# The tail of an attention and mixture-of-experts kernel: two tiles weighed earlier, one addition moved to VectorE, three stores moved ahead of a wait

## The chip, the cores and the metric

The kernel runs on one core of one Trainium2 chip. The metric is the device time of one execution in microseconds (us). Before the change three executions took 305.67, 306.22 and 307.02 us; their median, 306.22 us, is the time before.

## What is computed

Four sequences of 1024 tokens with 256 features pass through one layer: a normalisation with scale and shift, attention over four sink keys and the last 128 keys, a gated residual, a second normalisation, and a mixture of 16 experts of which each token takes two, beside a shared expert. Only the last lines bear on the change:

```python
g = jnp.einsum('th,ehm->etm', x, w_gate)
u = jnp.einsum('th,ehm->etm', x, w_up)
eo = jnp.einsum('etm,emh->eth', jax.nn.silu(g) * u, w_down)
routed = jnp.einsum('te,eth->th', route.astype(x.dtype), eo)
...
x = x + gb * _L0_ffn_ref(...)
```

Each token's result is x plus the gate gb times the weighted sum of its two experts' rows.

## The kernel before

The order of work on each engine is written out by hand, and engines meet at semaphores. Tokens are cut into 32 tiles of 128. In the expert stage tokens lie sorted by expert in up to 80 tiles of 128 rows. For each, TensorE multiplies, ScalarE copies the product y into SBUF (`ex_y`), and GpSimd scatters its rows by an indirect DMA (`put`, line 685) into `ys` in device memory, where the two rows of each token end up side by side. 68 expert tiles are written out one by one; a loop does the rest, here one turn of four, and the `y` of the last tile is copied and scattered behind the loop.

Each of the 32 token tiles then goes through these steps, in the order of tiles:

- SyncE loads its rows of `ys`, 256 KB, into a buffer (`load_rows`, line 477). Two tiles share a buffer of a pair. Tiles 10 and 11 lie in `pt_win`, 12 and 13 in `mod_bc`, 14 to 17 in `h_sb`, 18 to 23 in `wmod_sb`, and 24 to 31 in `w_gu`, whose expert weights must no longer be needed.
- ScalarE multiplies the first row by its weight into a PSUM bank (`weigh`, line 923).
- VectorE adds the second row times its weight (`both`, line 1920), then multiplies by the gate (`gated`, line 1925, or for two tiles `gated_pair`, line 1930).
- x is added: by GpSimd (`add_out`, line 690, or `add_pair`, line 695) for tiles 0 to 25, by VectorE (`last_add`, line 1938) for tiles 26 to 31.
- SyncE stores the tile, 128 KB, or a pair, 256 KB (`save`, line 486).

Tiles 0 to 9 pass all steps but the store within the expert stage, and tile 10 all but the addition and the store; this is `HEAD` = 11, `FIRST_PAIR` = 12, `BY_DVE` = 26. The tail is what follows the loop. SyncE's queue there holds, in order: the loads of tiles 14 to 23, the stores of tiles 6 to 10, the waits for the last scatters (`y_out`), for the last token loads and for `both` of tile 11, the loads of tiles 24 to 31, then the stores of tiles 11 to 31. SyncE passes a wait only when it is met, and nothing behind it is issued before. All its transfers are on one DMA queue.

Of the kernel before, what the change touches and what calls it, by code (L numbers as in the profile page):

```python
# [21 lines left out]
UNROLL = 4  # L22


def bass_adaln_attention_moe(nc, x, wq, wk, wv, wo, gate_w, w_gate, w_up, w_down, ws_gate, ws_up,
# [11 lines left out]
    TILES = B * TPB  # L37
    GROUP = 4
# [27 lines left out]
    with ExitStack() as ctx:  # L66
# [199 lines left out]
        PAIR = 2  # L266
# [20 lines left out]
        def weigh_at(t):  # L287
            d, odd = divmod(t - half_loaded(0) - LAG - 2, 2)
            return d if d >= 0 and not odd and d < TILES else None
# [9 lines left out]

        HEAD = sum(weigh_at(t) is not None for t in range(SURE))  # L300
        FIRST_PAIR = HEAD + HEAD % PAIR
        SUM_BANKS = 2, 3, 5

        names = """
# [98 lines left out]
        def _(sp):  # L403
# [74 lines left out]
                             .rearrange("(p n) d -> p n d", n=TOPK)).then_inc(got_sem(p)[0], 16)  # L478

            def save(t, n):  # L480
                if t < BY_DVE:
                    sp.wait_ge(S["out_ready"], t + n)
                else:
                    sp.wait_ge(S["last_ready"], t + n - BY_DVE)
                b, j = divmod(t, TPB)
                sp.dma_start(out[b, j * P:(j + n) * P, :].rearrange("(t p) d -> p t d", p=P),
                             xs[:, t * D:(t + n) * D].rearrange("p (t d) -> p t d", d=D)).then_inc(S["saved"], 16)
# [39 lines left out]
            for d in range(loaded, AHEAD * PAIR):  # L527
                if d % GROUP == 0:
                    half_done(d // GROUP)
                load_rows(d)  # L530
            for t in range(kept, HEAD):
                save(t, 1)
                kept += 1
            for k in range(UNROLL):
                wait_apart(sp, y_out[k], (fours if k < UNROLL - 1 else fours + 1) * 16)
                wait_apart(sp, xt_in[k], sp.snap(fours + OWN_FOURS) * 16)
# [2 lines left out]
            sp.wait_ge(S["both_ready"], HEAD + 1)  # L539
            for d in range(AHEAD * PAIR, TILES):  # L540
                load_rows(d)
            if kept % PAIR:
                save(kept, 1)
                kept += 1
            for t in range(kept, TILES - GROUP, PAIR):
                save(t, PAIR)
            for t in range(TILES - GROUP, TILES):
                save(t, 1)
            sp.wait_ge(S["saved"], 16 * (kept + (TILES - GROUP - kept) // PAIR + GROUP))

        @block.gpsimd
        def _(pool):
# [135 lines left out]
            def add_out(d):  # L688
                pool.wait_ge(S["gated_ready"], d + 1)
                pool.tensor_tensor(xcols(d), xcols(d), got(d, 0), ALU.add).then_inc(S["out_ready"], 1)  # L690
# [28 lines left out]
            wait_apart(pool, ex_y_sb[UNROLL - 1], pool.snap(fours + OWN_FOURS))  # L719
            put(NEXT_COL, UNROLL - 1, y_out[UNROLL - 1])  # L720

            for d in range(sum(weigh_at(t - 2) is not None for t in range(SURE)), FIRST_PAIR):
                add_out(d)
            for d in range(FIRST_PAIR, BY_DVE, PAIR):
                add_pair(d)

# [1 line left out]
        def _(act):  # L728
# [177 lines left out]
            def ex_y(k, n, y):  # L906
                act.wait_ge(ex_y_ps[k], n)
                copy(y_sb[y], bank[6 + k % 2][:, 0:D]).then_inc(ex_y_sb[k], 1)
# [36 lines left out]
            with act.Fori(1, fours) as owned:  # L945
# [3 lines left out]
                for k in range(UNROLL):  # L949
# [2 lines left out]
                    ex_s(k, n)  # L952
                    wait_apart(act, y_out[(k - 1) % UNROLL], owned * 16)
                    ex_y((k - 1) % UNROLL, n if k >= 1 else u, UNROLL + (k - 1) % UNROLL)
            ex_y(UNROLL - 1, act.snap(fours + OWN_FOURS), UNROLL - 1)

            for k in (UNROLL - 2, UNROLL - 1):
                wait_apart(act, ex_ht[k], act.snap(fours + OWN_FOURS))
            for d in range(HEAD, TILES):
                weigh(d)  # L960

        @block.tensor
# [417 lines left out]
        def _(dve):  # L1380
# [537 lines left out]
            def both(d):  # L1918
                dve.wait_ge(S["part_ready"], d + 1)
                v.scalar_tensor_tensor(sum_of(d), got(d, 1), w_tok[:, d + TILES:d + TILES + 1],  # L1920
                                       first_bank(d)[:, 0:D], ALU.mult, ALU.add).then_inc(S["both_ready"], 1)
# [75 lines left out]
            for d in range(FIRST_PAIR, TILES, PAIR):  # L1997
                both(d)
                if d > FIRST_PAIR:
                    gated_pair(d - PAIR)  # L2000
                elif HEAD < FIRST_PAIR:
                    gated(HEAD)
                both(d + 1)
                if d - PAIR >= BY_DVE:
                    last_add(d - PAIR, PAIR)
            for d in range(TILES - PAIR, TILES):
# [31 lines left out]
```

## Time and profile before

| | |
|---|---|
| median of three executions | 306.22 us (305.67 to 307.02) |
| the profiled execution | 307.58 us, of which 305.7 us is the span from the first to the last instruction |
| TensorE, VectorE, ScalarE, GpSimd busy | 86%, 74%, 54%, 65% of the span |
| expert stage ends (the last `y` copied) | about 283.6 us into the span |
| tail, from there to the end of the span | about 22 us |

The profile was taken in another execution than the three, and that one took 1.36 us longer than the median. Times in the text are us from the start of its span. The shares are means over stages with different limits: TensorE has no work after 283.2 us.

### The profile page before, as it was taken

What the parts mean: (1) busy time and instruction counts of PE and PEld (TensorE: products, weight loads), DVE (VectorE), ACT (ScalarE), POOL (GpSimd) and SP (SyncE); (2) the same over time, 40 slices, a digit from 0 to 9 for tenths busy, and PEclk for the clock granted to TensorE, in tenths of its full rate; (3) what the DMA queues carried; (4) which work ended last, traced back from release to release, by engine and by line L of the source; (5) the groups of instructions that cost most, each with busy time, mean ns of one, the idle gap of its engine ahead of it and who ended that gap; (6) DMA issues with size and microseconds to landing.
All of it is one profiled execution on the core that took longest, in us unless ns stands there. A gap on an engine that the chain in (4) does not pass through costs nothing.

```text
span 305.7 us, 5969 instructions
## 1 busy us (share of the span) xinstructions
PE 261.6 (86%) x1665; PEld 207.5 (68%) x1666; DVE 227.5 (74%) x886; ACT 165.0 (54%) x524; POOL 198.8 (65%) x243
## 2 busy tenths in 40 slices
PE   3998999989989999899976999999999999988000
PEld 3364567757866677757744899899999999777000
DVE  0576789898899888997999855644555688885876
ACT  4033762369355764478124566566666777755641
POOL 6711505847877587848764777666666678886860
PEclk9999999999999999999999999999999999999655
DMA  7928709994332233202175965655557889989698
GB/s 256 343 82 325 229 2 282 324 313 144 112 109 94 92 115 122 76 18 93 73 221 186 312 228 152 188 177 178 179 166 213 269 252 270 311 282 324 242 312 310
DMA packets 41436, 60.96 MB, mean 199 GB/s; under 512 B 5092, under 2 KB 29880, under 8 KB 41404
## 3 DMA queue, kind: packets, MB, share of 16 engines
q1 hardware_dynamic: 34312, 40.63, 43.5%
q0 software_dynamic: 6528, 18.36, 16.2%
q10 hardware_dynamic: 564, 1.59, 1.5%
q8 instruction: 14, 0.23, 0.3%
q14 instruction: 18, 0.15, 0.2%
HBM read 34.08 MB, written 26.46 MB: 198 GB/s over the span
## 4 chain that ended last, share of the span: by engine, by line
PE 54%; DVE 23%; DMA 7%; POOL 5%; issue 5%; ACT 2%; SPq 2%; DVEq 0%; POOLq 0%; ACTq 0%
PE bank L1328 15%; PE bank L968 9%; PE bank L1338 8%; PE bank L1167 6%; POOL ys L685 4%; PE bank L1107 3%; PE bank L1133 3%; PE bank L1012 2%; DVE xs L1509 2%; DMA ht<-in_L_attn_x_dram 2%; PE bank L1187 2%; DVE h_sb L1479 2%; DMA ys<-pt_win,row_i 2%; PE bank L982 2%; DMA w_gu<-ys 2%
## 5 line engine op out<-in xcount | busy, mean ns | idle before, releaser
L627 POOL DMA_INDIRECT slots<-h_sb,slot_i x64 | 63.5, 992 | 28.7 <-issue 15.3
L1328 PE MATMUL bank<-ht,v_wide 128*128 128x128 f32 x576 | 76.2, 275 | 1.4 <-DVE xs L1509 1.4
L1328 PEld LDWEIGHTS bank<-ht,v_wide 128*128 128x128 f32 x576 | 70.1, 192 | 1.8 <-DVE xs L1509 1.7
L685 POOL DMA_INDIRECT ys<-pt_win,row_i x36 | 35.5, 987 | 15.8 <-ACT pt_win L729 10.1
L685 POOL DMA_INDIRECT ys<-y_more,row_i x36 | 35.0, 971 | 16.1 <-ACT y_more L729 10.9
L1338 PE MATMUL bank<-w_dn,act_t 128*128 x144 | 43.4, 383 | 1.4 <-DVE act_t L1909 1.4
L1909 DVE TENSOR_TENSOR act_t<-bank,sg 128x128 f32<-128x128 f32 x72 | 20.9, 290 | 31.9 <-ACT sg L917 31.5
L729 ACT ACTIVATE ht<-bank 128x256 f32<-128x256 f32 x104 | 39.6, 380 | 7.5 <-PE bank L968 6.9
L1752 DVE COPY v_wide<-w_gu 128x512 f32 x75 | 35.5, 473 | 4.7 <-issue 4.5
L1167 PE MATMUL bank<-w_route,ht 128*128 128x272 f32 x128 | 35.5, 400 | 2.8 <-DVE act_sb L1495 1.4
L968 PE MATMUL bank<-ident,p_win 128*128 128x128 f32 x198 | 35.6, 275 | 2.5 <-DMA p_win<-slots 1.1
L968 PEld LDWEIGHTS bank<-ident,p_win 128*128 128x128 f32 x198 | 26.0, 141 | 13.8 <-issue 3.7
L917 ACT ACTIVATE sg<-bank 128x128 f32<-128x128 f32 x72 | 19.9, 277 | 27.8 <-PE bank L1328 26.7
L1167 PEld LDWEIGHTS bank<-w_route,ht 128*128 128x128 f32 x128 | 22.7, 190 | 11.0 <-ACT ht L729 4.3
L754 ACT ACTIVATE sg<-bank 128x128 f32<-128x128 f32 x32 | 9.2, 286 | 38.7 <-PE bank L1167 38.7
L729 ACT ACTIVATE pt_win<-bank 128x256 f32<-128x256 f32 (+1 forms) x52 | 23.5, 452 | 10.0 <-PE bank L1338 7.6
L633 POOL TENSOR_TENSOR scaled<-scaled,mod_bc 128x256 f32<-128x256 f32 x28 | 20.7, 749 | 10.5 <-ACT scaled L788 6.1
L1338 PEld LDWEIGHTS bank<-w_dn,act_t 128*128 128x128 f32 x144 | 21.8, 192 | 2.3 <-issue 2.2
L1187 PE MATMUL bank<-wsd_gated,act_t 128*128 128x256 f32 x64 | 20.2, 398 | 0.9 <-ACT act_t L729 0.3
L772 ACT ACTIVATE p_win<-bank,less_max 128x128 f32<-128x128 f32 x64 | 18.3, 373 | 3.3 <-DVE less_max L1424 3.3
L622 POOL TENSOR_TENSOR rstd<-veps,minus_half 128x1 f32<-128x1 f32 (+3 forms) x13 | 10.3, 794 | 14.1 <-DVE veps L1464 14.0
L729 ACT ACTIVATE y_more<-bank 128x256 f32<-128x256 f32 x36 | 13.8, 383 | 6.6 <-PE bank L1338 6.6
(275 smaller groups left out, 512.3 us busy)
## 6 DMA issues: line engine op xcount, KB each, us to landing
p_win<-slots SPq DMA_DIRECT2D x67, 136.0 KB
slots<-pads SPq DMA_DIRECT2D x28, 136.0 KB
xs<-in_L_attn_x_dram SPq DMA_DIRECT2D x3, 1024.0 KB
wmod_sb<-ys SPq DMA_DIRECT2D x12, 256.0 KB, 5.0
mod_bc<-mod_rows_out SPq DMA_DIRECT2D x4, 512.0 KB, 6.0
w_dn<-in_L_ffn_w_down_dram SPq DMA_DIRECT2D x1, 2048.0 KB, 9.1
h_sb<-ys SPq DMA_DIRECT2D x8, 256.0 KB, 3.7
out_dram<-xs SPq DMA_DIRECT2D x16, 128.0 KB
```

The source lines that it names most:

```text
L627: pool.indirect_dma_start(out=slots, out_offset=bass.IndirectOffsetOnAxis(ap=slot_i[:, k, j:j + 1], axis=0), in_=h_sb[:, j, :], in_offset= ...
L633: pool.tensor_tensor(scaled[:, j, :], scaled[:, j, :], mbc(b, CB), ALU.mult).then_inc(S["x_scaled"], 1)
L685: pool.indirect_dma_start(out=ys, out_offset=bass.IndirectOffsetOnAxis(ap=row_i[:, col:col + 1], axis=0), in_=y_sb[y], in_offset=None).the ...
L729: copy = lambda o, i: act.activation(o, i, ACT.Copy)
L917: act.activation(sg[:, k, :], bank[2 + k % 2][:, 0:P], ACT.Silu).then_inc(ex_silu[k], 1)
L968: return nc.tensor.transpose(o, i, ident[0:n, 0:n])
L1167: last = mm(bank[1][:, 0:NR], ht[:, (j - 1) % UNROLL, k, :], w_route[:, k, :], start=(k == 0), stop=(k == C - 1))
L1187: mm(bank[3][:, 0:D], act_t[:, (j - 3) % UNROLL, :], wsd_gated[:], start=True, stop=True)\
L1328: last = mm(bank[2 + k % 2][:, half * P:(half + 1) * P], w_now[:, k, c, half * M:(half + 1) * M], ht[:, k, c, :], start=(c == 0), stop=(c ...
L1338: mm(bank[6 + k % 2][:, 0:D], act_t[:, k, :], w_dn[:, ds(e, D)], start=True, stop=True)\
L1752: return v.tensor_copy(w_now[:, k, :, :], w_gu[:].rearrange("p (c n) -> p c n", c=C)[:, :, ds(e, 2 * M)])
L1909: v.tensor_tensor(act_t[:, k, :], bank[2 + k % 2][:, P:2 * P], sg[:, k, :], ALU.mult)\
```

## The change

ScalarE weighs tiles 11 and 12 ahead of the copy of the last `y`. VectorE adds x to tiles 10 and 11 (`last_add`, one instruction over both), behind `both` of tile 13; GpSimd no longer does. The stores run from tile 10 on in pairs, and those of the pairs 10/11, 12/13 and 14/15 stand ahead of the waits for the last scatters. The counts that the stores wait for follow the new lists `pool_adds` and `dve_adds`.

```diff
+        IN_STAGE = sum(weigh_at(t - 2) is not None for t in range(SURE))
+        dve_adds = [d for d in range(TILES) if IN_STAGE <= d < FIRST_PAIR or d >= BY_DVE]
+        pool_adds = [d for d in range(TILES) if d not in dve_adds]
...
             def save(t, n):
-                if t < BY_DVE:
-                    sp.wait_ge(S["out_ready"], t + n)
+                if t in pool_adds:
+                    sp.wait_ge(S["out_ready"], pool_adds.index(t) + n)
                 else:
-                    sp.wait_ge(S["last_ready"], t + n - BY_DVE)
+                    sp.wait_ge(S["last_ready"], dve_adds.index(t) + n)
...
-            for t in range(kept, HEAD):
-                save(t, 1)
-                kept += 1
+            whole = IN_STAGE + IN_STAGE % PAIR
+            saves = [(t, 1) for t in range(kept, whole)]
+            saves += [(t, PAIR) for t in range(whole, TILES - GROUP, PAIR)]
+            saves += [(t, 1) for t in range(TILES - GROUP, TILES)]
+            before_last = whole - kept + (FIRST_PAIR - whole) // PAIR + 2
+            for t, n in saves[:before_last]:
+                save(t, n)
             for k in range(UNROLL):
                 wait_apart(sp, y_out[k], (fours if k < UNROLL - 1 else fours + 1) * 16)
...
-            for d in range(sum(weigh_at(t - 2) is not None for t in range(SURE)), FIRST_PAIR):
-                add_out(d)
             for d in range(FIRST_PAIR, BY_DVE, PAIR):
                 add_pair(d)
...
-            ex_y(UNROLL - 1, act.snap(fours + OWN_FOURS), UNROLL - 1)
-
             for k in (UNROLL - 2, UNROLL - 1):
                 wait_apart(act, ex_ht[k], act.snap(fours + OWN_FOURS))
-            for d in range(HEAD, TILES):
+            for d in range(HEAD, HEAD + 2):
+                weigh(d)
+            ex_y(UNROLL - 1, act.snap(fours + OWN_FOURS), UNROLL - 1)
+            for d in range(HEAD + 2, TILES):
                 weigh(d)
...
                 both(d + 1)
+                if d == FIRST_PAIR:
+                    last_add(IN_STAGE, FIRST_PAIR - IN_STAGE)
```

SyncE's queue behind the loop before, from the last load of tiles up to 23; `out_dram` rows are the stores, `w_gu<-ys` the loads of tiles 24 to 31, and the rows of line 372 with those around them are the waits:

```order
L477 DMA wmod_sb<-ys 128x512 [waits out_ready] x3
L486 DMA out_dram<-xs 128x256 [waits out_ready] x5
L372 ISA
L372 ISA [waits y_out0]
L372 ISA [waits xt_in0,y_out1,xt_in1,y_out2,xt_in2]
L477 DMA w_gu<-ys 128x512 [waits y_out3,xt_in3,both_ready,four_out1,four_out0]
L477 DMA w_gu<-ys 128x512 x7
L486 DMA out_dram<-xs 128x256 [waits out_ready]
L486 DMA out_dram<-xs 128x2x256 [waits out_ready] x7
L486 DMA out_dram<-xs 128x2x256 [waits last_ready]
L486 DMA out_dram<-xs 128x256 [waits last_ready] x4
```

The same stretch of SyncE's queue now:

```order
L480 DMA wmod_sb<-ys 128x512 [waits out_ready] x3
L489 DMA out_dram<-xs 128x256 [waits out_ready] x4
L489 DMA out_dram<-xs 128x2x256 [waits last_ready]
L489 DMA out_dram<-xs 128x2x256 [waits out_ready] x2
L375 ISA
L375 ISA [waits y_out0]
L375 ISA [waits xt_in0,y_out1,xt_in1,y_out2,xt_in2]
L480 DMA w_gu<-ys 128x512 [waits y_out3,xt_in3,both_ready,four_out1,four_out0]
L480 DMA w_gu<-ys 128x512 x7
L489 DMA out_dram<-xs 128x2x256 [waits out_ready] x5
L489 DMA out_dram<-xs 128x2x256 [waits last_ready]
L489 DMA out_dram<-xs 128x256 [waits last_ready] x4
```

Ahead of the waits one store of tile 10 has become three stores of pairs, the last two of which wait for additions on GpSimd.

VectorE's first instructions behind the loop before (tile 11 is read from `pt_win`, 12 and 13 from `mod_bc`, 14 to 17 from `h_sb`):

```order
L1920 SCALAR_TENSOR_TENSOR bank<-pt_win,w_tok,bank 128x256 [waits part_ready]
L1920 SCALAR_TENSOR_TENSOR bank<-mod_bc,w_tok,bank 128x256 [waits part_ready]
L1925 TENSOR_TENSOR pt_win<-bank,mod_bc 128x256 [waits both_ready]
L1920 SCALAR_TENSOR_TENSOR bank<-mod_bc,w_tok,bank 128x256 [waits part_ready]
L1920 SCALAR_TENSOR_TENSOR bank<-h_sb,w_tok,bank 128x256 [waits part_ready]
L1930 TENSOR_TENSOR mod_bc<-bank,mod_bc 128x2x256 [waits both_ready]
```

VectorE's first instructions behind the loop now:

```order
L1921 SCALAR_TENSOR_TENSOR bank<-pt_win,w_tok,bank 128x256 [waits part_ready]
L1921 SCALAR_TENSOR_TENSOR bank<-mod_bc,w_tok,bank 128x256 [waits part_ready]
L1926 TENSOR_TENSOR pt_win<-bank,mod_bc 128x256 [waits both_ready]
L1921 SCALAR_TENSOR_TENSOR bank<-mod_bc,w_tok,bank 128x256 [waits part_ready]
L1939 TENSOR_TENSOR xs<-xs,pt_win 128x512 [waits gated_ready]
L1921 SCALAR_TENSOR_TENSOR bank<-h_sb,w_tok,bank 128x256 [waits part_ready]
L1931 TENSOR_TENSOR mod_bc<-bank,mod_bc 128x2x256 [waits both_ready]
```

One addition over tiles 10 and 11 stands ahead of `both` of tile 14 and of the gating of pair 12/13.

## Rows read from the trace of the kernel before

**Rows 1.** Chain that ended last: start, length, what; loop's end to span's end

```profile
282.02 0.48 issue
...
284.42 4.15 DMA ys<-pt_win,row_i
...
288.65 0.02 SPq L374
...
288.72 0.03 SPq L539
...
288.79 0.33 SPq L477
...
290.11 5.04 DMA w_gu<-ys
...
302.35 0.43 DVE xs L1938
```

**Rows 2.** Timeline of ScalarE: start, length, line, operation, count, idle before and its releaser

```profile
281.84 0.38 ACT L729 ACTIVATE y_more<-bank 128x256 f32<-128x256 f32 x1 [0.16 <-PE bank L1338]
283.23 0.38 ACT L729 ACTIVATE pt_win<-bank 128x256 f32<-128x256 f32 x1 [1.01 <-PE bank L1338]
283.51 0.47 ACT L923 ACTIVATE bank<-pt_win,w_tok 128x256 f32<-128x256 f32 x1
283.91 0.47 ACT L923 ACTIVATE bank<-mod_bc,w_tok 128x256 f32<-128x256 f32 x1
```

**Rows 3.** Timeline of VectorE in the tail, columns as in rows 2

```profile
284.02 0.49 DVE L1920 SCALAR_TENSOR_TENSOR bank<-pt_win,w_tok,bank 128x256 f32<-128x256 f32 x1 [1.68 <-ACT bank L923]
284.42 0.49 DVE L1920 SCALAR_TENSOR_TENSOR bank<-mod_bc,w_tok,bank 128x256 f32<-128x256 f32 x1
...
285.93 0.69 DVE L1930 TENSOR_TENSOR mod_bc<-bank,mod_bc 128x512 f32<-128x512 f32 x1
...
295.68 0.49 DVE L1920 SCALAR_TENSOR_TENSOR bank<-w_gu,w_tok,bank 128x256 f32<-128x256 f32 x1 [1.55 <-ACT bank L923]
...
298.52 0.68 DVE L1938 TENSOR_TENSOR xs<-xs,w_gu 128x512 f32<-128x512 f32 x1
299.13 0.48 DVE L1920 SCALAR_TENSOR_TENSOR bank<-w_gu,w_tok,bank 128x256 f32<-128x256 f32 x1
```

**Rows 4.** Timeline of GpSimd: the last two scatters and the additions behind them

```profile
283.02 0.96 POOL L685 DMA_INDIRECT ys<-y_more,row_i  x1 [0.37 <-issue]
284.42 0.96 POOL L685 DMA_INDIRECT ys<-pt_win,row_i  x1 [0.44 <-issue]
285.40 1.41 POOL L690 TENSOR_TENSOR xs<-xs,pt_win 128x256 f32<-128x256 f32 x2
286.76 1.26 POOL L695 TENSOR_TENSOR xs<-xs,mod_bc 128x512 f32<-128x512 f32 x1
288.13 2.64 POOL L695 TENSOR_TENSOR xs<-xs,h_sb 128x512 f32<-128x512 f32 x2
```

**Rows 5.** Timeline of SyncE: the first store behind the loads of tiles 24 to 31

```profile
292.48 0.63 SPq L486 DMA_DIRECT2D out_dram<-xs  x1
```

**Rows 6.** The loads of line 477 from 255 us on: issue to landing

```profile
DMA to landing us min/median/max: 3.3/4.8/6.3
```

**Rows 7.** Windows: stretch, its length, busy us of engines, TensorE's clock, DMA share, GB/s

```profile
288.00:289.00 1.00, 0.00 (x0) 0.00 (x0) 1.00 (x3) 0.52 (x2) 0.89 (x2) 0.50 0.02 8
...
303.00:304.00 1.00, 0.00 (x0) 0.00 (x0) 0.00 (x0) 0.00 (x0) 0.00 (x0) 0.50 1.04 365
```

**Rows 8.** Timeline of VectorE: two copies of expert weights in the expert stage

```profile
269.57 0.93 DVE L1752 COPY v_wide<-w_gu 128x512 f32 x1
...
281.93 0.42 DVE L1752 COPY v_wide<-w_gu 128x512 f32 x1
```

**Rows 9.** Timeline of GpSimd: what it did beside those two copies

```profile
270.11 0.96 POOL L690 TENSOR_TENSOR xs<-xs,wmod_sb 128x256 f32<-128x256 f32 x1
...
281.69 0.96 POOL L685 DMA_INDIRECT ys<-y_more,row_i  x1 [0.56 <-issue]
```

More of the change, by code:

```diff
@@ L541, in _ @@
                 load_rows(d)
[L542 to L549, printed above, removed]
+            for t, n in saves[before_last:]:
+                save(t, n)
+            sp.wait_ge(S["saved"], 16 * (kept + len(saves)))
         @block.gpsimd
```

## The prediction

> **What bounds the kernel now.** The chain of waits is read first, backwards from the end, since only what stands on it can move the time. It ends on VectorE's last addition, at 302.35 + 0.43 = 302.78 us; the last store and its landing follow [rows 1]. Before it VectorE works without a pause from 295.68, where it had been idle for 1.55 us [rows 3]. What ended that wait is in the chain: a load of `ys` into `w_gu`, issued at 290.11, that took 5.04 us [rows 1]. It belongs to the second pair of the eight loads of tiles 24 to 31. The first of these was issued at 288.79, as soon as the last scatter had landed: GpSimd began it at 284.42 and it took 4.15 us, to 288.57 [rows 1]. So the tail has this order: last scatter lands, SyncE issues the last loads, their second pair lands, VectorE works to the end. Whatever moves the first of those loads moves the end.
>
> The timelines of the engines then show what has room. ScalarE idles for 1.01 us before the last y, VectorE for 1.68 us before tile 11 [rows 2, 3]. The DMA engines stand still between 288 and 289 us (a share of 0.02) and are full near the end (1.04 at 303 us) [rows 7]. The change fills the first kind of gap with work and the second with stores.
>
> **Two tiles weighed ahead of the last y.** The copy of the y before it starts at 281.84, and ScalarE issues the next instruction 0.28 us after a copy (283.23 to 283.51) [rows 2]: 282.12. The way out of the loop comes on top, which no row shows for ScalarE. The nearest are GpSimd's gap there, 0.44 against 0.37 us inside the loop, so 0.07 [rows 4], and TensorE's 0.48 us of issue [rows 1]. I take 0.3, between them: tile 11 is weighed at 282.42, tile 12 0.40 us later (the spacing of two weighings) [rows 2], and ScalarE is free at 283.22, just when y comes at 283.23. At 0.48 the copy of y starts 0.17 late. That still costs nothing: it ends at 283.61, and GpSimd is on the scatter before until 283.02 + 0.96 = 283.98 [rows 2, 4]. So this part is free, and tile 13 is weighed at 283.51, where tile 11 was.
>
> **VectorE.** `both` follows its weighing by 0.51 us (283.51 to 284.02) [rows 2, 3]: tile 11 at 282.93, 1.09 earlier than now. Then `both` of 12, the gating of 11 and `both` of 13 at about 0.40 us each (284.02 to 284.42) [rows 3], which ends at 284.5; the weighing of 13 is done by then. The new addition over tiles 10 and 11 is new at this place; the same instruction on tiles 26 and 27 holds VectorE for 0.61 us (298.52 to 299.13) [rows 3]. `both` of 14 ends at 285.5, and there the gating of pair 12/13 starts, against 285.93 now [rows 3]: of 1.09 us gained, 0.6 go into the addition, and 0.4 remain. They are no gain at the end, as VectorE merely reaches its wait at 295.68 earlier.
>
> **GpSimd** loses two additions, 1.41 us [rows 4], but it needs the gated pairs. Now it starts on pair 12/13 at 286.76, 0.14 us after that is gated (285.93 + 0.69) [rows 3, 4]. By the same steps it starts at 285.5 + 0.69 + 0.14 = 286.33, ends 1.26 later at 287.6, and begins pair 14/15 after a gap of 0.11 (288.02 to 288.13), for 2.64 / 2 = 1.32 us [rows 4]: done at 289.0.
>
> **The stores ahead of the waits** are the costly part, since SyncE issues in order. Pair 10/11 (ready at 285.1) and 12/13 (287.6) go out while the scatter is under way. Pair 14/15 goes out at 289.05, 0.5 us after the scatter landed at 288.57. Issuing it takes between 0.33 us, the shortest issue, and 0.63, that of a store [rows 1, 5]; I take 0.45. Then come eleven waits, all met by now. In the trace SyncE takes 0.07 us for each (288.65, 288.72, 288.79) [rows 1]; before, all but the last three were passed while the scatter was still under way. Eleven are 0.77 us; three, if SyncE runs ahead in some way, 0.21. The first load of tile 24 is then issued at 289.05 + 0.45 + 0.77 = 290.3 (at the least 289.6), against 288.79: **1.5 us late**, with ends 0.8 and 1.7.
>
> **What that does to the end.** Five more tiles (11 to 15, 655 KB) leave the crowded last stretch, which is 1.8 us at the 365 GB/s of 303 us [rows 7]. But the last store waits for VectorE, not for those in front of it, except by what they hold it up; I give this 0 to 0.4 us and take 0.2. In the profiled execution the delay goes through wholly, as VectorE already waits 1.55 us for the second pair: 307.58 + 1.5 - 0.2 = 308.9. That execution was 1.36 us longer than the median, though, and its load took 5.04 us where loads of this kind take 3.3 at the least and 4.8 in the middle [rows 1, 6]. At 3.3 the pair would land at 293.4 and `both` of tile 26 could start some 0.5 later, 293.9, against the 295.68 - 1.55 = 294.13 at which VectorE is free [rows 3]: up to 0.3 us of the delay are then hidden. So the median moves by 1.5 - 0.2 - 0.3 = **1.0 us**, to 306.22 + 1.0 = 307.2, and by 0.1 to 1.7 with the ends above (0.8 - 0.4 - 0.3; 1.7 - 0).
>
> **The rivals.**
> (a) Forecast: the loads go out late, and the tail is 0.4 to 1.5 us longer: 307.2. For it speak the fixed order of SyncE's queue and the lack of any other wait on the chain.
> (b) Slower beyond that: VectorE's new addition reads both operands from SBUF while GpSimd works. A copy of VectorE beside an addition of GpSimd took 0.93 us instead of 0.42 [rows 8, 9], 0.51 more. If the new addition is held up so, the gating of pair 12/13, both additions of GpSimd and the loads come 0.5 later still: 1.5 + 0.5 = 2.0, or 308.2. It decides once the addition takes over 1.1 us. Against it: GpSimd issues the last scatter at that moment, 284.42 to 285.38 [rows 4], and the copy beside a scatter took the plain 0.42 us [rows 8, 9].
> The Trainium skill (GPSIMD Engine Reference, section Key points) has GpSimd share its SBUF interfaces with VectorE, in conflict with VectorE's instructions on two SBUF inputs; by that rule the new addition is such an instruction, and 308.2 would be the time if a scatter counted as such use.
> (c) The stores are hidden: the scatter lands later than in this trace (by over 0.7 us, as it now shares the DMA engines with pair 10/11), or GpSimd is done with 14/15 by 288.5, so that the waits of SyncE end where they did. The loads are then 0 to 0.5 late and the lighter end pays for it: 306.0.
> (d) Faster: the DMA engines' backlog, not VectorE, sets the end in the usual execution. Then most of the 1.8 us comes back, if the loads are also not late: 306.22 - 1.8 = 304.4. For it speaks the share of 1.04 to the end [rows 7], against it that the last addition ends at 302.78 and the last load's users are on the chain, not a store [rows 1].
>
> **How the numbers follow.** 0.5%, 1.5 us, is about what a measurement can tell from no change: slower begins at 307.75, faster ends at 304.7. Chances: (a) 0.60, of which 0.06 lie above 307.75; (b) 0.19; (c) 0.13; (d) 0.08, of which 0.02 fall short of 1.5 us. So slower 0.25, same 0.54 + 0.13 + 0.02 = 0.69, faster 0.06. The time is that of (a), 307.2. The range runs from 305.7, the lower part of (c), to 308.3, (b) with its price: some 0.2 is left out, (d) and the far ends.
>
> **What would show it.** In the new profile: the weighing of tile 11 near 282.4 and the last y's copy still at 283.2; the addition over 10 and 11 at 284.5 in 0.6 to 0.7 us; GpSimd done with 14/15 at 289.0; SyncE's first `w_gu` load about 1.3 us behind the landing of the last scatter, not 0.2; VectorE's wait for the second pair about 0.4 + 1.5 us longer; the DMA engines busy between 288 and 289. It is wrong if the first load still follows the scatter by 0.2 us, or if the chain ends on a store behind other stores.

## The result and the profile after

| | before | changed |
|---|---|---|
| time, median of 20 runs each, us | 306.92 (305.67 to 309.5) | 308.57 (306.98 to 309.44) |
| ratio, 95% interval | | 1.0043 [1.0025, 1.0062] |
| profiled execution: time / span, us | 307.58 / 305.7 | 308.59 / 306.7 |

The change costs 0.43%, some 1.3 us of 306.9 [0.8, 1.9]; the two medians differ by 1.65 us. The forecast was +1.0 us (0.33%), "same" by the bound of 0.5%, which the interval reaches over. The runs of before had a median 0.7 us higher in this comparison than in the runs that the forecast started from, so the two are compared as differences: 308.57 itself lies above the 308.3 at which the forecast's range ends, while +1.3 to +1.65 us lies within the -0.5 to +2.1 us that the range allows from 306.22.

The chain that ended last in the changed kernel (start, length, what), from GpSimd's addition over tiles 14/15 to VectorE's last addition; it answers to [rows 1]:

```profile
288.14 1.28 POOL xs L697
...
289.43 0.37 SPq L489
...
289.85 0.04 SPq L375
...
289.94 0.02 SPq L377
...
290.67 0.03 SPq L546
...
290.74 0.34 SPq L480
...
293.02 5.39 DMA w_gu<-ys
...
298.43 0.49 ACT bank L923
...
304.16 0.43 DVE xs L1939
```

Before, the chain went from the scatter's landing through SyncE's last three waits to the first load. Now a GpSimd addition, a store (289.43) and a column of waits (289.85 to 290.70) stand there: 290.74 - 289.43 = 1.31 us from that store to the first load of tile 24. In this profile the load on the chain is also another one, the first of the third pair (it starts at 293.02, when its issue ends). That is not so in every profile: in a second one of the same kernel (`changed again` below) it is the first of the second pair, as before:

```profile
291.65 4.54 DMA w_gu<-ys
```

ScalarE (start, length, line, operation, count, idle time before and what ended it), answering to [rows 2]: tile 11, tile 12, the last y's copy.

```profile
282.46 0.48 ACT L923 ACTIVATE bank<-pt_win,w_tok 128x256 f32<-128x256 f32 x1
282.88 0.46 ACT L923 ACTIVATE bank<-mod_bc,w_tok 128x256 f32<-128x256 f32 x1
283.72 0.38 ACT L729 ACTIVATE pt_win<-bank 128x256 f32<-128x256 f32 x1 [0.38 <-PE bank L1339]
```

VectorE, same columns, answering to [rows 3]: the added addition over tiles 10/11, the gating of 12/13, and its first steps on the last three pairs and tile 30.

```profile
284.90 0.72 DVE L1939 TENSOR_TENSOR xs<-xs,pt_win 128x512 f32<-128x512 f32 x1
...
285.94 0.68 DVE L1931 TENSOR_TENSOR mod_bc<-bank,mod_bc 128x512 f32<-128x512 f32 x1
...
294.73 0.49 DVE L1921 SCALAR_TENSOR_TENSOR bank<-w_gu,w_tok,bank 128x256 f32<-128x256 f32 x1 [2.19 <-ACT bank L923]
...
297.05 0.49 DVE L1921 SCALAR_TENSOR_TENSOR bank<-w_gu,w_tok,bank 128x256 f32<-128x256 f32 x1 [0.84 <-ACT bank L923]
...
298.94 0.49 DVE L1921 SCALAR_TENSOR_TENSOR bank<-w_gu,w_tok,bank 128x256 f32<-128x256 f32 x1 [0.42 <-ACT bank L923]
```

The three rows are the first `both` of tiles 24, 26 and 28. VectorE now waits for three pairs of loads, 2.19 + 0.84 + 0.42 = 3.45 us, where it had one such wait, of 1.55 us for the second pair [rows 3]. In `changed again` the third wait is absent and the sum is 2.19 + 0.94 = 3.13 us. What it gained by starting earlier, and the delay, stand in these waits.

GpSimd, same columns, answering to [rows 4]: the last scatter, pair 12/13, pairs 14/15 and 16/17, and its last addition, over 24/25.

```profile
284.90 0.96 POOL L687 DMA_INDIRECT ys<-pt_win,row_i  x1 [0.77 <-ACT pt_win L729]
286.77 1.26 POOL L697 TENSOR_TENSOR xs<-xs,mod_bc 128x512 f32<-128x512 f32 x1 [0.91 <-DVE mod_bc L1931]
288.14 2.65 POOL L697 TENSOR_TENSOR xs<-xs,h_sb 128x512 f32<-128x512 f32 x2
...
298.27 1.26 POOL L697 TENSOR_TENSOR xs<-xs,w_gu 128x512 f32<-128x512 f32 x1 [1.05 <-DVE w_gu L1931]
```

The windows of the changed kernel, answering to [rows 7] (last two numbers: DMA share and GB/s):

```profile
288.00:289.00 1.00, 0.00 (x0) 0.00 (x0) 1.00 (x3) 0.51 (x2) 0.90 (x2) 0.50 0.13 48
289.00:290.00 1.00, 0.00 (x0) 0.00 (x0) 1.00 (x3) 0.49 (x2) 0.89 (x2) 0.50 0.75 259
...
302.00:304.00 2.00, 0.00 (x0) 0.00 (x0) 1.97 (x6) 0.00 (x0) 0.00 (x0) 0.50 0.72 254
303.00:304.00 1.00, 0.00 (x0) 0.00 (x0) 0.97 (x3) 0.00 (x0) 0.00 (x0) 0.50 0.38 132
```

The last stretch is lighter, as wanted: 254 GB/s over 302 to 304 us, where the same stretch of the kernel before had:

```profile
302.00:304.00 2.00, 0.00 (x0) 0.00 (x0) 0.74 (x2) 0.00 (x0) 0.00 (x0) 0.50 1.07 374
```

What that brings is read from SyncE's last wait for a store, first before, then in the changed kernel (us, times, longest):

```profile
SPq L66 <- DMA out_dram<-xs: 2.1, 1, 2.1
```

```profile
SPq L66 <- DMA out_dram<-xs: 1.4, 1, 1.4
```

In every kernel here that issues ten stores behind the last loads that wait is 1.4 us; with thirteen it is 2.1 (before), with twelve 1.7 (e1) and 2.3 (e10). So an emptier end gives 0.7 us here. One part of the end had not been read for the prediction: line 66, where each engine closes the program. Durations in ns (least, median, most), then the first and the last start in us. Before:

```profile
L66 POOLq DRAIN  x1: 8254/8254/8254, 296.9 to 296.9; - x1
...
L66 SPq COMPARE_BRANCH  x1: 38/38/38, 305.3 to 305.3; - x1
```

The changed kernel:

```profile
L66 POOLq DRAIN  x1: 8244/8244/8244, 298.2 to 298.2; - x1
...
L66 SPq COMPARE_BRANCH  x1: 38/38/38, 306.3 to 306.3; - x1
```

GpSimd's closing DRAIN starts with its last addition and lasts 8.25 us. Before, it ends at 296.9 + 8.25 = 305.15, just ahead of SyncE (305.3). Now it ends at 298.2 + 8.24 = 306.4, with SyncE (306.3). It is a second path to the end, nearly as long as VectorE's, and it too begins with a late load: GpSimd's last addition needs the gating of pair 24/25, which stands behind `both` of tile 26 on VectorE, hence behind the second pair of loads.

### The profile page after: what moved, and what is told of

Read it like the earlier page. It is cut to its first block, busy times and chain, and to the rows that moved or that the text cites. A ratio compares the mean times of both kernels' runs of the same rounds, so it can differ in the third digit from the quotient of the medians.

```text
span 306.7 us, 5968 instructions
## 1 busy us (share of the span) xinstructions
PE 262.0 (85%) x1665; PEld 207.6 (68%) x1666; DVE 226.7 (74%) x887; ACT 165.2 (54%) x524; POOL 196.6 (64%) x241
## 4 chain that ended last, share of the span: by engine, by line
PE 61%; DVE 23%; DMA 6%; issue 4%; SPq 2%; ACT 2%; POOL 1%; DVEq 0%; ACTq 0%; POOLq 0%
PE bank L1329 18%; PE bank L969 10%; PE bank L1339 9%; PE bank L1168 6%; PE bank L1108 4%; PE bank L1134 3%; PE bank L1013 2%; DMA ht<-in_L_attn_x_dram 2%; DVE xs L1510 2%; PE bank L1188 2%; DVE h_sb L1480 2%; PE bank L983 2%; DMA w_gu<-ys 2%; DMA p_win<-slots 1%; DVE st L1451 1%
## 5 line engine op out<-in xcount | busy, mean ns | idle before, releaser
L1910 DVE TENSOR_TENSOR act_t<-bank,sg 128x128 f32<-128x128 f32 x72 | 20.8, 288 | 33.1 <-ACT sg L917 32.9
L1753 DVE COPY v_wide<-w_gu 128x512 f32 x75 | 33.8, 451 | 4.5 <-issue 4.4
L1168 PEld LDWEIGHTS bank<-w_route,ht 128*128 128x128 f32 x128 | 22.7, 190 | 11.0 <-ACT ht L729 4.3
L1339 PEld LDWEIGHTS bank<-w_dn,act_t 128*128 128x128 f32 x144 | 21.8, 192 | 3.0 <-issue 3.0
L1188 PE MATMUL bank<-wsd_gated,act_t 128*128 128x256 f32 x64 | 20.2, 398 | 1.0 <-ACT act_t L729 0.3
L772 ACT ACTIVATE p_win<-bank,less_max 128x128 f32<-128x128 f32 x64 | 18.3, 374 | 3.2 <-DVE less_max L1425 3.2
```

The lines of the kernel that those rows point to most:

```text
L1168: last = mm(bank[1][:, 0:NR], ht[:, (j - 1) % UNROLL, k, :], w_route[:, k, :], start=(k == 0), stop=(k == C - 1))
L1188: mm(bank[3][:, 0:D], act_t[:, (j - 3) % UNROLL, :], wsd_gated[:], start=True, stop=True)\
L1339: mm(bank[6 + k % 2][:, 0:D], act_t[:, k, :], w_dn[:, ds(e, D)], start=True, stop=True)\
L1753: return v.tensor_copy(w_now[:, k, :, :], w_gu[:].rearrange("p (c n) -> p c n", c=C)[:, :, ds(e, 2 * M)])
L1910: v.tensor_tensor(act_t[:, k, :], bank[2 + k % 2][:, P:2 * P], sg[:, k, :], ALU.mult)\
```

## The experiments

Every ratio is against the kernel before, run beside it on the same chip, 12 executions of each experiment. The start of the whole tail moves from execution to execution: the last scatter began anywhere from 282.8 to 286.6 us in the fourteen profiles. So times in the tail are counted from the start of that scatter, called P here; "load" is SyncE's first load of tile 24. The last two columns come from one profile each, so a few tenths of a us between two rows can be scatter. A run e7, the kernel before without the stores of tiles 12 to 15, gave no time; e9 bounds the same thing. `changed again` is the changed kernel itself, run a second time beside the last experiment.

| kernel | ratio [95%] | load - P, us | span's end - P, us |
|---|---|---|---|
| before | 1 | 4.37 | 21.3 |
| changed | 1.0043 [1.0025, 1.0062] | 5.84 | 21.8 |
| changed again | 1.0037 [1.0007, 1.0068] | 5.83 | 21.9 |
| e1 one pair ahead | 1.0003 [0.9974, 1.0032] | 4.90 | 21.0 |
| e2 stores from ScalarE | 1.0004 [0.9980, 1.0027] | 4.78 | 21.5 |
| e3 waits first | 1.0013 [0.9986, 1.0041] | 5.41 | 21.7 |
| e4 more waits | 1.0086 [1.0055, 1.0116] | 6.79 | 22.2 |
| e5 stores only | 1.0047 [1.0020, 1.0073] | 6.32 | 23.0 |
| e6 no weighing ahead | 1.0064 [1.0037, 1.0091] | 6.70 | 22.7 |
| e8 addition back on GpSimd | 1.0038 [1.0008, 1.0068] | 4.51 | 22.0 |
| e9 five stores left out | 0.9973 [0.9945, 1.0002] | 4.28 | 20.2 |
| e10 one pair, gate first | 1.0003 [0.9974, 1.0032] | 4.54 | 20.8 |
| e11 ScalarE's stores, gate first | 0.9977 [0.9949, 1.0006] | 4.15 | 19.5 |
| e12 the same once more | 0.9981 [0.9950, 1.0011] | 4.38 | 19.6 |

Where the load comes over 5.8 us after P, the time is longer by 0.37% or more. Where it comes within 5 us, it isn't, with one exception (e8), which has another cause.

**e1: the stores of 12/13 and 14/15 put back behind the loads**, all else as changed.

```diff
-            before_last = whole - kept + (FIRST_PAIR - whole) // PAIR + 2
+            before_last = whole - kept + (FIRST_PAIR - whole) // PAIR
```

> The changed kernel with only the store of pair 10/11 ahead of the waits; pairs 12/13 and 14/15 are stored behind the last loads again. Theory 'order': the loads of tiles 24 to 31 come late because SyncE holds two stores that wait for GpSimd, and eleven waits, in front of them. Then the first of these loads follows the last scatter's landing by 0.2 us again and the time falls by 1.0 to 1.8 us against the changed kernel, to about the time before or up to 0.4 us below it (306.5 to 307.0). Theory 'traffic': the loads land late because the bytes of the extra stores are in the DMA engines in front of them. It expects the same here. A third, that the addition on VectorE or the two early weighings cost the time, expects the time to stay at the changed kernel's, +1.0 to +1.5 us over before.

1.0003. Its chain shows the loads directly behind the last scatter again (284.13 + 4.67 = 288.80):

```profile
284.13 4.67 DMA ys<-pt_win,row_i
...
289.03 0.33 SPq L480
...
290.36 4.51 DMA w_gu<-ys
```

So without the two stores ahead of the waits no loss is seen. The early weighings and the addition on VectorE cost nothing that can be told within 0.3%, and by themselves bring nothing; e5 shows the other half, the stores alone.

**e2: the same two stores, at nearly the same time, from ScalarE's queue.** SyncE's list loses them; in ScalarE's loop over the last weighings stands:

```diff
             for d in range(HEAD + 2, TILES):
+                if d in (20, 22):
+                    t = d - 8
+                    act.wait_ge(S["out_ready"], pool_adds.index(t) + PAIR)
+                    b, j = divmod(t, TPB)
+                    act.dma_start(out[b, j * P:(j + PAIR) * P, :].rearrange("(t p) d -> p t d", p=P),
+                                  xs[:, t * D:(t + PAIR) * D].rearrange("p (t d) -> p t d", d=D))\
+                        .then_inc(S["saved"], 16)
                 weigh(d)
```

> The changed kernel with the stores of pairs 12/13 and 14/15 issued by ScalarE, between its weighings (ahead of tiles 20 and 22), so that they are in the DMA engines at the same time as now but not in SyncE's queue. Theory 'order': first load 0.2 us behind the scatter's landing, so 1.0 to 1.8 us less than the changed kernel, about 306 to 307 us, and no slower than the kernel with one pair ahead. Theory 'traffic': as slow as the changed kernel, +1.0 to +1.5 us over before, since the bytes are the same. ScalarE should lose nothing: it waits 0.5 us for VectorE between weighings there, and an issue takes about 0.4 us.

1.0004. The same bytes go out early, 3.6 and 5.0 us after P where it was 3.2 and 4.5 in the changed kernel, and the loss is gone. It was SyncE's order that cost the time, not the transfers; e4 shows the same from the other side, a delay without a byte more. No gain appears either, although SyncE's last store took 1.4 us: e8 and e12 show where it stayed.

**e3: the waits put ahead of the two stores**, only that for the last scatter left behind them.

```diff
-            for t, n in saves[:before_last]:
+            for t, n in saves[:before_last - 2]:
                 save(t, n)
             for k in range(UNROLL):
-                wait_apart(sp, y_out[k], (fours if k < UNROLL - 1 else fours + 1) * 16)
+                if k < UNROLL - 1:
+                    wait_apart(sp, y_out[k], fours * 16)
                 wait_apart(sp, xt_in[k], sp.snap(fours + OWN_FOURS) * 16)
...
             sp.wait_ge(S["both_ready"], HEAD + 1)
+            for t, n in saves[before_last - 2:before_last]:
+                save(t, n)
+            wait_apart(sp, y_out[UNROLL - 1], (fours + 1) * 16)
```

> The changed kernel with the waits that are met early (all but the one for the last scatter of the last y) put ahead of the stores of pairs 12/13 and 14/15. Theory 'order': passing them behind the stores costs 0.7 us (ten waits at 0.07 us), so the first load comes 0.5 to 0.8 us earlier than in the changed kernel, at about 1.2 us behind the landing, and the time falls by 0.5 to 0.8 us. If SyncE's waits cost nothing once met, or traffic is what counts, no difference.

1.0013, between the two and apart from neither. In its trace the store of 14/15 is issued at 288.86 and the first load at 289.53, 0.67 us later instead of 1.31. The load comes only 0.43 us sooner after P than in the changed kernel (0.5 to 0.8 were expected), because the new order holds the stores up too. They now stand behind the wait for the scatter before the last, which landed at 282.86 + 5.23 = 288.09:

```profile
282.86 5.23 DMA ys<-y_more,row_i
...
288.43 0.38 SPq L489
...
288.86 0.46 SPq L489
```

So the store of 14/15 goes out 4.74 us after P instead of 4.53. The load is still 1.0 us later than before: by this trace the waits are part of the delay, and what remains is the place of the stores.

**e4: fourteen more waits, all met, ahead of the loads.**

```diff
             sp.wait_ge(S["both_ready"], HEAD + 1)
+            for k in range(14):
+                wait_apart(sp, xt_in[k % UNROLL], sp.snap(fours + OWN_FOURS) * 16)
             for d in range(AHEAD * PAIR, TILES):
```

> The changed kernel with 14 more waits, all met long before, between the others and the first load of tile 24: a delay of these loads alone, without another byte or operation. Theory 'order': 14 times 0.07 to 0.1 us, so the first load is 1.0 to 1.4 us later and so is the end, by at least 0.8 us for each 1.0 us. Theory 'traffic' or an end bound by the DMA engines: the loads go out later but the stores behind them too, the queue drains by the same time, under 0.5 us.

1.0086. The chain, from the store of 14/15 to the first load:

```profile
289.85 0.37 SPq L489
...
292.02 0.02 SPq L377
...
292.10 0.34 SPq L480
```

2.25 us instead of 1.31: 0.94 us for fourteen waits, 0.067 each (in this kernel such a wait is followed by a semaphore increment, line 377, which is the row that the trace has for it). By the two ratios the time grew by 0.43% over the changed kernel, 1.3 us (each ratio known to 0.2 or 0.3%). In the profiles the end comes only 0.3 to 0.4 us later after P than in the two of the changed kernel. So the time grows with the delay alone, and how much of it reaches the end isn't settled by this run.

**e5: the stores' part alone**, put into the kernel before, additions and weighings as they were.

```diff
-            for t in range(kept, HEAD):
-                save(t, 1)
-                kept += 1
+            saves = [(t, 1) for t in range(kept, HEAD - 1)]
+            saves += [(t, PAIR) for t in range(HEAD - 1, TILES - GROUP, PAIR)]
+            saves += [(t, 1) for t in range(TILES - GROUP, TILES)]
+            before_last = HEAD - 1 - kept + 3
+            for t, n in saves[:before_last]:
+                save(t, n)
...
```

> The kernel before with the third part of the change alone: pairs 10/11, 12/13 and 14/15 stored ahead of the waits, the last y copied ahead of the weighings and x added to tiles 10 and 11 by GpSimd, as before. Theory 'order': GpSimd is done with pair 14/15 at about 289.4 us as in the profile of before, so SyncE's first load of tile 24 comes 1.2 to 1.4 us behind that, some 1.9 us later than before, as late as in the changed kernel: +1.0 to +1.6 us over before. Rival, that one of the other two parts costs the time: no slower than before (within 0.3 us).

1.0047, 1.4 us: a loss of the full size without the other two parts. The store of 14/15 is issued 289.82 - 284.81 = 5.01 us after P; in the changed kernel 4.53.

**e6: the weighings behind the last y again**, the rest as changed.

```diff
+            ex_y(UNROLL - 1, act.snap(fours + OWN_FOURS), UNROLL - 1)
             for k in (UNROLL - 2, UNROLL - 1):
                 wait_apart(act, ex_ht[k], act.snap(fours + OWN_FOURS))
-            for d in range(HEAD, HEAD + 2):
-                weigh(d)
-            ex_y(UNROLL - 1, act.snap(fours + OWN_FOURS), UNROLL - 1)
-            for d in range(HEAD + 2, TILES):
+            for d in range(HEAD, TILES):
                 weigh(d)
```

> The changed kernel without its first part: tiles 11 and 12 are weighed behind the last y again, the addition on VectorE and the stores stay changed. If the early weighings hold up the last y's copy and its scatter, this is faster than the changed kernel, by up to 0.4 us. Theory 'order' expects the opposite: VectorE begins 1.1 us later, with the addition over 10 and 11 in front of the gating of pair 12/13, so GpSimd is done with 14/15 some 0.6 us later than in the changed kernel, and the first load of tile 24 and the end are 0.4 to 0.8 us later: +1.7 to +2.1 us over before.

1.0064, 2.0 us over before, as expected by theory 'order', though not apart from the changed kernel's 1.0043. The store goes out 290.74 - 285.34 = 5.40 us after P. So in these profiles the early weighings bring it forward by 5.40 - 4.53 = 0.87 us. They help the stores ahead of the waits: with those stores gone (e1) no gain is left that the time shows.

**e8: e2 with the addition over tiles 26/27 on GpSimd again**, to relieve VectorE.

```diff
-        BY_DVE = TILES - 3 * PAIR
+        BY_DVE = TILES - 2 * PAIR
```

> The changed kernel with pairs 12/13 and 14/15 stored from ScalarE's queue, and x added to tiles 26 and 27 by GpSimd instead of VectorE. If VectorE's work behind the second or third pair of loads sets the end, it loses one addition of 0.6 us there and the time falls by 0.3 to 0.6 us against the same kernel without this, so to 0.3 to 0.6 us below before. If the landing of the third or fourth pair sets it, no difference.

1.0038, slower than before, where 0.3 to 0.6 us less was expected, although its load comes 4.51 us after P and VectorE ends at 303.04 us, 17.5 after P instead of 19.0 in e2. Line 66 tells why:

```profile
L66 POOLq DRAIN  x1: 8247/8247/8247, 299.1 to 299.1; - x1
...
L66 SPq COMPARE_BRANCH  x1: 38/38/38, 304.8 to 304.8; - x1
```

SyncE is done at 304.8 and then waits for the other engines:

```profile
SPq L66 <- PEq L66: 2.5, 1, 2.5
```

GpSimd's DRAIN ends at 299.1 + 8.25 = 307.35, and the span at 307.5. Here GpSimd's last addition sets the end. That wait is 0.2 us before, in the first profile of the changed kernel and in e9 to e12, but 0.5 in e2 and e5, 0.7 in e6, and in `changed again`:

```profile
SPq L66 <- PEq L66: 0.7, 1, 0.7
```

**e9: the kernel before without the five stores of tiles 11 to 15**, which stay unwritten. It bounds what an emptier end is worth when the loads are not late.

```diff
-            if kept % PAIR:
-                save(kept, 1)
-                kept += 1
-            for t in range(kept, TILES - GROUP, PAIR):
+            for t in range(kept + 5, TILES - GROUP, PAIR):
                 save(t, PAIR)
...
```

> The kernel before with the stores of tiles 11 to 15 left out (those five tiles of the output are not written): 655 KB less behind the last loads, and no wait or other instruction moved. It bounds what moving stores out of the last stretch can bring. If the DMA engines' backlog sets the end (the rival with 304.4 us), 1.8 us come back at 365 GB/s. If VectorE's chain behind the loads sets it, at most 0.8 us, by which the end behind VectorE's last addition shrank in the changed kernel. A third bound shows in the traces so far: GpSimd's closing DRAIN lasts 8.25 us from the start of its last addition, 296.9 to 305.2 us before, 0.3 us ahead of SyncE's own end at 305.5; it would leave 0.3 us at most.

0.9973 [0.9945, 1.0002]: 0.8 us, near the 0.7 us that SyncE's last wait loses, but the interval reaches 1 (the medians differ by 0.3 us), so the size is not shown. The interval ends at 1.7 us, so the full 1.8 us of the transfers didn't come back. The expectation's third bound, that GpSimd's DRAIN would leave 0.3 us at most, can't be tested at this precision; in e9's profile the DRAIN ended 19.8 us after P (298.2 + 8.24 - 286.62), against 20.7 before, so its end moves between profiles too.

**e10 and e11: the gating ahead of `both`** for the pairs loaded last, in e10 on top of e1, in e11 on top of e2. VectorE then gates pair 22/23 while it waits for the loads, and 24/25 before tile 26, so that GpSimd's last addition no longer needs the second pair of loads.

```diff
             for d in range(FIRST_PAIR, TILES, PAIR):
+                if d >= AHEAD * PAIR:
+                    gated_pair(d - PAIR)
                 both(d)
-                if d > FIRST_PAIR:
+                if FIRST_PAIR < d < AHEAD * PAIR:
                     gated_pair(d - PAIR)
-                elif HEAD < FIRST_PAIR:
+                elif d == FIRST_PAIR and HEAD < FIRST_PAIR:
                     gated(HEAD)
```

> The kernel with one pair stored ahead, and from tile 24 on VectorE gates a pair ahead of 'both' of the next one, not behind it, so while it waits for the next loads. If VectorE's chain behind the second pair's landing, and GpSimd's closing DRAIN behind its last addition (pair 24/25), set the end, both end 0.6 us or more earlier: 0.4 to 0.8 us less than the kernel with one pair ahead, about 0.3% below before. If the landing of the last pair or the DMA engines' backlog sets it: no difference.

1.0003, and not the 0.4 to 0.8 us less than e1 that were expected. VectorE ends 17.7 us after P instead of 18.3 in e1, and the DRAIN no longer counts, but now the stores do:

```profile
SPq L66 <- DMA out_dram<-xs: 2.3, 1, 2.3
```

> The same order of VectorE, on top of the kernel that stores pairs 12/13 and 14/15 from ScalarE's queue. Expected if VectorE's chain and GpSimd's DRAIN set the end: 0.4 to 1.0 us less than that kernel, as the DMA engines have less left at the end, so the lowest time of all, 0.3% below before. In the trace the DRAIN should end at or ahead of SyncE's last wait. If the DMA engines set the end: the same gain from the earlier stores should show in the run without five stores.

0.9977 [0.9949, 1.0006]. With the stores early from ScalarE's queue and the gating first, both ends are relieved in the trace: SyncE's last wait for a store is 1.4 us, its wait for the other engines 0.2.

**e12: e11 once more, beside the changed kernel itself.**

> The kernel of the last run once more (pairs 12/13 and 14/15 stored from ScalarE's queue, pairs gated ahead of 'both' from tile 24 on), beside the changed kernel on the same chip, since its interval of 0.9949 to 1.0006 did not part it from the time before. If its gain of 0.2% is real, it is 0.1 to 0.4% below before again, and 0.5 to 0.9% below the changed kernel. If it was scatter, it lies within 0.1% of before.

> The changed kernel itself, in the same call, so that the other kernels' times can be held against it on one chip: 0.25 to 0.6% over before, as in its first measurement, and its first load of tile 24 about 1.3 us behind the store of pair 14/15.

e12 gives 0.9981 [0.9950, 1.0011], a median of 306.46 against 308.86 us of the changed kernel and 307.23 of the one before. Nine of the changed kernel's twelve runs lie above the longest of e12 (307.9). VectorE in e12 as the loads arrive (columns as above):

```profile
292.14 0.69 DVE L1939 TENSOR_TENSOR wmod_sb<-bank,mod_bc 128x512 f32<-128x512 f32 x1
293.16 0.89 DVE L1929 SCALAR_TENSOR_TENSOR bank<-w_gu,w_tok,bank 128x256 f32<-128x256 f32 x2 [0.33 <-ACT bank L924]
294.15 0.69 DVE L1939 TENSOR_TENSOR w_gu<-bank,mod_bc 128x512 f32<-128x512 f32 x1
295.19 0.88 DVE L1929 SCALAR_TENSOR_TENSOR bank<-w_gu,w_tok,bank 128x256 f32<-128x256 f32 x2 [0.34 <-ACT bank L924]
```

and its two stores in ScalarE's queue, some 0.4 us each between weighings:

```profile
288.02 0.40 ACTq L966 DMA_DIRECT2D out_dram<-xs  x1
...
289.40 0.38 ACTq L966 DMA_DIRECT2D out_dram<-xs  x1
```

VectorE's waits here shrink to a third of a microsecond each, as gating fills them. Two measurements agree on about 0.2% below before, but neither interval alone excludes 1: the version is faster than the changed kernel, and a gain over before is likely and not shown.

## Why the prediction came out as it did

| step, counted from P, us | predicted | changed | changed again |
|---|---|---|---|
| gating of 12/13 begins | 1.08 | 1.04 | |
| GpSimd done with 14/15 | 4.58 | 4.52 | 4.51 |
| store of 14/15: issue / takes | 4.63 / 0.45 | 4.53 / 0.37 | 4.53 / 0.37 |
| waits behind it | 0.77 | 0.93 | 0.93 |
| first load of tile 24 | 5.88 | 5.84 | 5.83 |
| its delay against before | 1.5 | 1.47 | 1.46 |

**Two tiles weighed ahead.** Tile 11 was weighed at 282.46 (predicted 282.42). The last y's copy came at 283.72, not 283.2. ScalarE had been idle for 0.38 us by then and waited for TensorE, whose own idle time ahead of its last matmuls was 1.02 us here and 0.70 before. That time varies without regard to ScalarE's order: 1.04 in e9, which has the order of before, 0.34 in e12, which has the new one. Part one was free, as forecast; e1 agrees in time, within its 0.3%. The later y moved the last scatter, P, and VectorE's steps behind tile 12 alike, which is why the table counts from P.

**VectorE's addition.** It took 0.72 us, and the next instruction came 0.65 us after its start; 0.61 was predicted from [rows 3]. Rival (b) wanted over 1.1 us. It stood beside GpSimd's scatter (284.90 to 285.86), and no such slowing appeared. The rule of the Trainium skill named with (b) (GPSIMD Engine Reference, Key points: GpSimd shares SBUF interfaces with VectorE, in conflict with instructions on two SBUF inputs) would allow it; in this trace the addition beside a scatter took 0.72 us, against 0.68 for the one on tiles 26 and 27 without a scatter [rows 3], so no such conflict shows. The case beside an addition of GpSimd was not tried.

**GpSimd and SyncE.** The steps fit to within 0.2 us, and the errors cancel: the store's issue was 0.08 shorter, the waits 0.16 longer, with three rows of line 375 among them that take some 0.09 us each (289.85 to 289.94). e1, e2 and e5 show by the time that this is the cause; that the waits are part of it e4 shows by the time, e3 by its trace alone. Two of the signs that the prediction names need a word. It has the first load "about 1.3 us" behind the landing of the last scatter, but its own times give 290.3 - 288.57 = 1.7; measured were 1.7 us (landing at 284.90 + 4.1 = 289.0) and 1.4 in `changed again`. And it has the DMA engines busy between 288 and 289 us: their share there was 0.13 in the first profile, with 0.75 in the next us, and 0.49 in `changed again`.

**The end: here steps were missed.** The term for the lighter last stretch was mis-sized: 0.2 us taken (0 to 0.4), 0.8 measured in the profiles. From VectorE's end to SyncE's it took 305.3 - 302.78 = 2.5 us before and 306.3 - 304.59 = 1.7 now. The reasoning was that the last store waits for VectorE and not for stores in front of it; but the DMA engines were full until that moment [rows 7], so the store that came last landed 0.7 us late. The 1.04 at 303 us spoke for rival (d) more than the text allowed, though not for its 1.8 us (e9: 0.8, with an interval of 0 to 1.7).
Against this stands a path that the prediction did not have: GpSimd's DRAIN. It follows the late loads as VectorE does, and waits for no store. In `changed again` it cost 0.5 us (SyncE's wait for the others 0.7 instead of 0.2), in e2 0.3; in the profile of the changed kernel it just about ties. So a part of the mis-sized relief was taken back.
The prediction also put the whole longer wait of VectorE, 0.4 + 1.5 us more, on the second pair of loads. The sum is near that, 1.55 + 1.9 = 3.45 us in the changed kernel and 3.13 in `changed again`, but its place is not: the first pair now makes VectorE wait longest (2.19 us in both) and the second 0.84 and 0.94. Which pair is the last on the chain varies: the third in the first profile, the second, as the prediction had it, in the other.

**The sum.** From P to the end of the span the trace of the changed kernel has +1.47 (load), -0.14 (from the load to VectorE's end), -0.8 (to SyncE's end), in all +0.5, where the ratio says +1.3 [0.8, 1.9]. The part of the delay that is hidden is 0.14 here, where the prediction took 0.3. The profile of before may not be a good measure: its second pair's load took 5.04 us [rows 1], and the prediction took up to 0.3 us off for that. e1, whose time is that of before, was taken as another one, after the fact: its second pair took 4.51 us, VectorE ended 18.3 us after P, the span 21.0. Against it, `changed again` has its load 5.83 - 4.90 = 0.93 us later, VectorE's end (303.74) 0.96 later and the span's end 0.9 later; the ratios of the two differ by 0.34%, 1.0 us. So in this pair of profiles the delay of the loads passes to the end whole, nothing of it hidden; SyncE's last wait for a store is 0.3 us shorter (1.7 to 1.4), and its wait for GpSimd's DRAIN takes that back (0.3 to 0.7). That the load in e1 comes 0.5 us later after P than in before, at the same time, may be the scatter of single profiles; it is not explained. So the direction and its cause are shown, and how the 1.3 us add up is argued from single profiles. The forecast of +1.0 came near with its steps up to the first load met; at the end a relief taken too small and a path left out worked in opposite directions, and that part of the nearness is luck.

**The rivals.** (c), the stores hidden, fell: the load came 1.47 us late, not 0 to 0.5. (d) fell in time; 0.7 us of what it wanted shows in SyncE's last wait. The first sign named for a wrong prediction, a load 0.2 us behind the scatter, is seen only where the two stores are off SyncE's path, as in e1 (289.03 against 288.80); the second, a chain that ends on a store behind other stores, is not seen in the changed kernel.

## What to carry to other kernels

A store put ahead of a load in an in-order queue costs the load everything that the store waits for, and every met wait that used to pass while something else was under way; put such a store on the queue of an engine that has gaps (in e2 that took the loss away, and by itself brought no gain). Before emptying the end of a kernel, read how long its last store takes to land against one that lands alone: here that difference, 0.7 us, and not the 1.8 us of the bytes moved, was what an emptier end gave. And read the closing line of every engine, since one that does no work at the end may still be the last to finish.

## What was unexpected in the hardware

- GpSimd's closing DRAIN lasted 8.24 to 8.25 us in all fourteen profiles, counted from the start of its last addition, so about 7.0 us after that addition ends (298.27 + 1.26 = 299.5 to 306.4). Those of the other engines lasted 0.46 (VectorE), 0.49 to 0.82 (ScalarE) and 0.71 us (TensorE's weight loads). In e8 it set the end by 2.3 us. What it waits for isn't seen in the profile.
- A met wait of SyncE is not free: 0.067 us each over the fourteen of e4 (the wait with the semaphore increment behind it), and 0.93 us for the eleven of the changed kernel with the other rows between them.
- The tail's start, P, varies by 3.9 us between profiles (282.8 to 286.6), with a granted clock of 0.963 to 0.971 in all of them. A loss of 1.3 us can't be read from two spans; it takes many runs.
